# Cross attention and a mixture of experts on one core: two alternating accumulators for the experts' output, the choice's small tiles in PSUM, the second norm in four pieces

## The edit

The down products of even quads go to bank 4 and of odd quads to bank 7, and each is turned back into its own bank after the copy; loops take two quads at a time. An accumulation now waits for the output of two quads earlier (`out_made`), and the copy (`y_out`) comes behind `silu` of its block. The choice's `silu`, `marked` and `picked` tiles of all quads but the first lie in PSUM, beside the logits in bank 6; 1e-20 is added by a sum over three values; `split_route` follows `mark_experts` in block 4, and all pieces of the choice come behind the product of their block. The second norm of a quad is spread over blocks 3 to 6.

```diff
         taken = sb("taken", [P, 4, 8])
-        marked = sb("marked", [P, 4, EXPERTS + 8])
-        best_sum = sb("best_sum", [P, 4, 1])
-        best_inv = sb("best_inv", [P, 4, 1])
-        picked = sb("picked", [P, 4, EXPERTS])
+        first_marked = sb("first_marked", [P, 4, EXPERTS + 8])
+        best_sum = sb("best_sum", [P, 4])
+        best_inv = sb("best_inv", [P, 4])
+        first_picked = sb("first_picked", [P, 4, EXPERTS])
 
...
         out_sb = craw_flat[:, QT:2 * QT].rearrange("p (n d) -> p n d", n=4)
-        logit_fix, logit, logit_inv, logit_silu = [
+        logit_fix, logit, logit_inv, first_silu = [
             xn[:].rearrange("p k e -> p (k e)")[:, 64 * k:64 * k + 64].rearrange("p (t e) -> p t e", e=EXPERTS)
...
         route_t = probs[:, 1].rearrange("p h k -> p (h k)")[0:EXPERTS, 0:QT]
-        x2_bank, route_bank, y_bank = bank[6], bank[5], bank[4]
+        x2_bank, route_bank = bank[6], bank[5]
+
+        beside = lambda b, at, width: b[:, at:at + 4 * width].rearrange("p (t e) -> p t e", e=width)
+        silu_in = lambda b: beside(b, 64, EXPERTS) if b is not None else first_silu
+        marked_in = lambda b: beside(b, 128, EXPERTS + 8) if b is not None else first_marked[:]
+        picked_in = lambda b: beside(b, 256, EXPERTS) if b is not None else first_picked[:]
+        y_bank = [bank[4], bank[7]]
 
...
 
-            def down(quad, n):
+            def down(quad, odd, n, first=False):
                 if n == 0:
-                    at_least(pe, y_copied, quad)
-                    if isinstance(quad, int) and quad == 0:
-                        pe.wait_ge(x2_made, GROUPS)
+                    at_least(pe, out_made, quad - 1)
+                    if first:
                         pe.wait_ge(ffn_lo_made, 4)
-                if isinstance(quad, int) and quad == 0 and n == BLOCKS - 1:
+                if first and n == BLOCKS - 1:
                     pe.wait_ge(wd_filled, 2)
...
                 pe.wait_ge(*lo_made(quad, n))
-                last = three(acc[:], wd_hi[:, n, :], wd_lo[:, n, :], hid_hi[:, place(n)],
+                last = three(y_bank[odd][:], wd_hi[:, n, :], wd_lo[:, n, :], hid_hi[:, place(n)],
                              hid_lo[:, place(n)], start=(n == 0), stop=(n == BLOCKS - 1))
...
 
-            def turn_y(quad):
+            def turn_y(quad, odd):
                 pe.wait_ge(y_copied, quad + 1)
-                at_least(pe, out_made, quad)
                 for k in range(4):
-                    ins = nc.tensor.transpose(y_bank[:, k * P:(k + 1) * P], y_t[:, k * P:(k + 1) * P], ident[:])
+                    ins = nc.tensor.transpose(y_bank[odd][:, k * P:(k + 1) * P], y_t[:, k * P:(k + 1) * P], ident[:])
                 ins.then_inc(y_turned, 1)
 
-            def quad_body(quad, first, ahead):
+            def quad_body(quad, odd, ahead, first=False, second=False):
                 for n in range(BLOCKS):
...
                     if n >= LAG:
-                        down(quad, n - LAG)
+                        down(quad, odd, n - LAG, first)
                     elif not first:
-                        down(quad - 1, BLOCKS - LAG + n)
+                        down(quad - 1, 1 - odd, BLOCKS - LAG + n, second)
                     if n == 1 and ahead >= 1:
...
                     if n == LAG + 2 and not first:
-                        turn_y(quad - 1)
+                        turn_y(quad - 1, 1 - odd)
                     if n == 7 and ahead == 2:
-                        pe.wait_ge(logit_made, quad + 2)
                         turn_x2(quad + 2, x2_bank, xn2)
...
             pe.wait_ge(r_lo_made, 4 * PAIRS - 3)
-            quad_body(0, True, 2)
-            with pe.Fori(1, QUADS - 2) as quad:
-                quad_body(quad, False, 2)
-            quad_body(QUADS - 2, False, 1)
-            quad_body(QUADS - 1, False, 0)
+            quad_body(0, 0, 2, first=True)
+            quad_body(1, 1, 2, second=True)
+            with pe.Fori(1, QUADS // 2 - 1) as two:
+                quad_body(2 * two, 0, 2)
+                quad_body(2 * two + 1, 1, 2)
+            quad_body(QUADS - 2, 0, 1)
+            quad_body(QUADS - 1, 1, 0)
             for n in range(BLOCKS - LAG, BLOCKS):
-                down(QUADS - 1, n)
-            turn_y(QUADS - 1)
+                down(QUADS - 1, 1, n)
+            turn_y(QUADS - 1, 1)
 
...
 
-            def layer_norm2(quad, into):
-                act.wait_ge(rstd2_made, 2 * quad + 2)
-                if not isinstance(quad, int) or quad >= 2:
-                    act.wait_ge(x2t_done, quad)
-                for k in range(4):
+            def layer_norm2(quad, into, ks=range(4)):
+                if ks[0] == 0:
+                    act.wait_ge(rstd2_made, 2 * quad + 2)
+                    if not isinstance(quad, int) or quad >= 2:
+                        act.wait_ge(x2t_done, quad)
+                for k in ks:
                     last = nc.scalar.activation(into[:, k, :],
...
                                                 scale=rstd2[:, bass.ds(4 * quad + k, 1), :].rearrange("p a b -> p (a b)"))
-                last.then_inc(xn2_made, 1)
+                if ks[-1] == 3:
+                    last.then_inc(xn2_made, 1)
 
...
                         copy(x2_hi[:, 0, :], x2_f).then_inc(x2_hi_made, 1)
-                        logit_silus(0)
+                        logit_silus(0, None)
                     for j in range(4):
...
 
-            def logit_silus(quad):
+            def logit_silus(quad, home):
                 act.wait_ge(logit_made, quad + 1)
-                nc.scalar.activation(logit_silu[:], logit[:], ACT.Silu).then_inc(silu_of_logit, 1)
+                nc.scalar.activation(silu_in(home), logit[:], ACT.Silu).then_inc(silu_of_logit, 1)
 
...
 
-            def y_out(quad):
+            def y_out(quad, odd):
                 act.wait_ge(y_done, quad + 1)
-                copy(y_t, acc[:]).then_inc(y_copied, 1)
-
-            def quad_body(quad, first, ahead):
+                copy(y_t, y_bank[odd][:]).then_inc(y_copied, 1)
+
+            def quad_body(quad, odd, ahead, first=False):
                 for n in range(BLOCKS):
+                    silu(quad, n)
                     if n == LAG and not first:
-                        y_out(quad - 1)
-                    silu(quad, n)
+                        y_out(quad - 1, 1 - odd)
                     if first and n == 0:
...
                     if n == 2 and ahead >= 1:
-                        logit_silus(quad + 1)
+                        logit_silus(quad + 1, x2_bank)
                     if n == 6 and ahead >= 1:
                         route_out(quad + 1)
-                    if n == 5 and ahead == 2:
-                        layer_norm2(quad + 2, xn2)
+                    if n in (3, 4, 5, 6) and ahead == 2:
+                        layer_norm2(quad + 2, xn2, (n - 3,))
 
...
             route_out(0)
-            quad_body(0, True, 2)
-            with act.Fori(1, QUADS - 2) as quad:
-                quad_body(quad, False, 2)
-            quad_body(QUADS - 2, False, 1)
-            quad_body(QUADS - 1, False, 0)
+            quad_body(0, 0, 2, first=True)
+            quad_body(1, 1, 2)
+            with act.Fori(1, QUADS // 2 - 1) as two:
+                quad_body(2 * two, 0, 2)
+                quad_body(2 * two + 1, 1, 2)
+            quad_body(QUADS - 2, 0, 1)
+            quad_body(QUADS - 1, 1, 0)
             hid_high(QUADS - 1, BLOCKS - 1)
-            y_out(QUADS - 1)
+            y_out(QUADS - 1, 1)
 
...
                         dve.wait_ge(fill_made, 1)
-                        pick_experts(0)
-                        mark_experts(0)
-                        split_route(0)
+                        pick_experts(0, None)
+                        mark_experts(0, None)
+                        split_route(0, None)
                     if first and s < 3:
...
 
-            def pick_experts(quad):
+            def pick_experts(quad, home):
 
...
                 dve.wait_ge(logit_step, 2 * quad + 2)
-                real = score[:, :, 0:EXPERTS]
-                nc.vector.tensor_tensor(real, logit_silu[:], logit_inv[:], ALU.mult).then_inc(top_step, 1)
+                nc.vector.tensor_tensor(score[:, :, 0:EXPERTS], silu_in(home), logit_inv[:], ALU.mult
+                                        ).then_inc(top_step, 1)
                 wait_before(top_step, t0 + 1)
...
                 dve.wait_ge(top_step, t0 + 2)
+                nc.vector.memset(taken[:, :, 2:3], 1e-20).then_inc(top_step, 1)
+                dve.wait_ge(top_step, t0 + 3)
+                nc.vector.tensor_reduce(best_sum[:], taken[:, :, 0:3], AX_X, ALU.add).then_inc(top_step, 1)
+
+            def mark_experts(quad, home):
+                t0 = 8 * quad
+                marked = marked_in(home)
+                dve.wait_ge(top_step, t0 + 4)
                 nc.vector.memset(taken[:, :, 2:8], -1.0).then_inc(top_step, 1)
```

(57 more changed lines are left out.)

## The program it belongs to

```python
x = x + xattn(layernorm(x), ctx, ctx, mask, Wq, Wk, Wv, Wo, bo)  # 64 sequences x 64 tokens, d 128, 16 heads of 64
h = layernorm(x).reshape(-1, 128)                                # 4096 tokens

shared = silu(h @ ws_gate) * (h @ ws_up) @ ws_down               # 64 wide
scores = sigmoid(h @ gate_w.T)                                   # 16 experts
topk_w, topk_idx = top_k(scores, 2)
topk_w = topk_w / (topk_w.sum(-1, keepdims=True) + 1e-20) * 2.5
route = zeros((T, 16)).at[arange(T)[:, None], topk_idx].set(topk_w)
g = einsum('th,ehm->etm', h, w_gate)
u = einsum('th,ehm->etm', h, w_up)
eo = einsum('etm,emh->eth', silu(g) * u, w_down)
x = x + einsum('te,eth->th', route, eo) + shared
```

## The kernel as it stood

| | before |
|---|---|
| median of the timed runs, us | 545.99 |
| time of the profiled execution, us | 545.95 |
| its span, us | 544.2 |
| granted TensorE clock, mean | 0.997 |
| busy over the span: PE / DVE / POOL / ACT | 94% / 81% / 66% / 61% |
| DMA | 33.69 MB, 62 GB/s |
| from `score` to `score` of the next quad, mean us | 22.5 |

### Its profile

The page is one execution under the profiler, slowest core; times in us unless marked ns, Lnnn a source line. Parts: engine busy times, 40 slices in busy tenths (PEclk is TensorE's granted clock), DMA queues, the critical chain, the costliest instruction groups (busy, mean ns, idle before and its releaser), DMA issues.

```text
span 544.2 us, 11277 instructions
## 1 busy us (share of the span) xinstructions
PE 513.2 (94%) x3328; PEld 403.3 (74%) x3328; DVE 438.5 (81%) x990; ACT 334.2 (61%) x630; POOL 357.1 (66%) x350
## 2 busy tenths in 40 slices
PE   6989999999999999999999997897998989989986
PEld 4667788788788788788778775785776867768674
DVE  5699888888889789789789789849898678786854
ACT  3667666666666667667567576835674756647453
POOL 3546756755755766666656666537887877778784
PEclk9999999999999999999999998999999999999999
DMA  8141011011011011011010030022514225143251
GB/s 268 25 145 39 1 40 40 2 39 39 0 39 39 0 39 39 0 39 38 0 39 29 0 124 0 2 90 71 156 40 138 99 79 171 42 137 107 73 173 39
DMA packets 21000, 33.69 MB, mean 62 GB/s; under 512 B 3890, under 2 KB 8050, under 8 KB 20850
## 3 DMA queue, kind: packets, MB, share of 16 engines
q1 hardware_dynamic: 20080, 31.84, 18.7%
q10 hardware_dynamic: 898, 1.58, 0.9%
HBM read 31.04 MB, written 2.36 MB: 61 GB/s over the span
## 4 chain that ended last, share of the span: by engine, by line
PE 60%; POOL 12%; DVE 12%; issue 7%; ACT 5%; DMA 1%; POOLq 0%; ACTq 0%; DVEq 0%; SPq 0%
PE bank L480 12%; PE bank L481 11%; PE bank L482 11%; PE bank L521 10%; POOL keys L442 9%; PE bank L541 9%; PE bank L530 5%; POOL r_lo L447 2%; DVE keys L1256 2%; DVE r_lo L985 2%; ACT keys L937 1%; ACT r_hi L788 1%; DVE score L1215 1%; DMA keys<-in_wq 1%; ACT probs L856 1%
## 5 line engine op out<-in xcount | busy, mean ns | idle before, releaser
L442 POOL TENSOR_TENSOR keys<-keys 128x512 f32<-128x512 f32 x64 | 93.6, 1468 | 36.8 <-DVE keys L1256 34.7
L985 DVE TENSOR_TENSOR r_lo<-bank,r_hi 128x512 fp32r<-128x512 f32 (+1 forms) x135 | 84.4, 683 | 39.0 <-ACT r_hi L788 36.7
L379 POOL TENSOR_TENSOR probs<-probs,inv 128x512 f32<-128x512 f32 x62 | 64.4, 1060 | 71.7 <-DVE inv L1079 71.7
L788 ACT ACTIVATE r_hi<-bank 128x512 fp32r<-128x512 f32 (+1 forms) x135 | 70.1, 603 | 54.3 <-PE bank L541 54.3
L371 POOL TENSOR_TENSOR probs<-probs,row_max 128x512 f32<-128x512 f32 x62 | 64.7, 1044 | 41.5 <-DVE row_max L1063 41.5
L788 ACT ACTIVATE r_hi<-keys 128x512 fp32r<-128x512 f32 x64 | 40.3, 630 | 67.8 <-POOL keys L442 66.5
L480 PE MATMUL bank<-ct_hi,m_hi 128*128 128x256 f32 x256 | 76.0, 297 | 1.8 <-DVE m_lo L985 1.2
L788 ACT ACTIVATE keys<-bank 128x512 f32<-128x512 f32 x128 | 72.6, 590 | 7.8 <-PE bank L482 6.1
L480 PE MATMUL bank<-r_hi,b_hi 128*128 128x256 f32 x256 | 72.9, 285 | 0.1
L1256 DVE TENSOR_TENSOR keys<-bank,keys 128x512 f32<-128x512 f32 x64 | 43.9, 686 | 35.4 <-ACT keys L937 27.2
L481 PE MATMUL bank<-r_hi,b_lo 128*128 128x256 f32 x256 | 72.4, 283 | 0.0
(11 more groups left out here) (139 smaller groups left out, 1252.5 us busy)
## 6 DMA issues: line engine op xcount, KB each, us to landing
keys<-routes SPq DMA_DIRECT2D x128, 128.0 KB, 2.9
craw<-in_ctx SPq DMA_DIRECT2D x32, 128.0 KB, 2.8
ctr<-in_ctx_t SPq DMA_DIRECT2D x16, 128.0 KB, 2.3
xt<-in_x_t SPq DMA_DIRECT2D x16, 128.0 KB, 2.4
out_x<-craw SPq DMA_DIRECT2D x8, 256.0 KB, 2.8
xall<-in_x SPq DMA_DIRECT2D x1, 1536.0 KB, 6.9
keys<-in_w_gate SPq DMA_DIRECT2D x1, 576.0 KB, 3.4
keys<-in_wq SPq DMA_DIRECT2D x2, 256.0 KB, 4.0
```

The costliest lines, as they stand in the source:

```text
L379: nc.gpsimd.tensor_tensor(part, part, inv[:, 8 * half:8 * half + 8].unsqueeze(2).to_broadcast([P, 8, SEQ]), ALU.mult).then_inc(probs_made, 1)
L442: nc.gpsimd.tensor_tensor(at, at, ring[:, n, :], ALU.mult).then_inc(scaled, 1)
L788: copy = lambda dst, src: nc.scalar.activation(dst, src, ACT.Copy)
L985: sub = lambda dst, a, b: nc.vector.tensor_tensor(dst, a, b, ALU.subtract)
```

## A guess before measuring

TensorE was taken to set the pace in the experts' stage, so only its idle time could be won: 7.5 + 3.8 + 1.2 = 12.5 us, less 3 us, a gain of 9.5 us. Predicted 536.5 us, range 532.5 to 542.5.

## On the chip

The kernel now needs 2.4% less time.

The changed kernel takes 532.96 us (median of four runs, 532.54 to 535.05) against 546.68 us: a ratio of 0.9756, 95% interval 0.9724 to 0.9788, 13.7 us less. (546.68 us is the median of the kernel before with a fourth run; the forecast started from the 545.99 us of three.) The profiled executions have spans of 544.2 and 531.4 us at a granted clock of 0.997 and 0.996. Up to 350 us the two traces agree within 0.1 us of TensorE's busy time.

A forecast was written before the change was run, and what follows sets the result against it.

The forecast's parts named there:

- The second accumulator for 7.5 us: Experts' stage, quad changes: TensorE's seven waits for ScalarE's copy out of the only accumulator, 7.5 us, would go.
- VectorE's lateness for 3.8 us: Experts' stage: TensorE's six waits for VectorE's products, 3.8 us, read as VectorE late behind the choice's small tiles, would go.
- The route tile for 1.2 us: Between 360 and 544 us: 1.2 us of waiting for the route tile would go.
- The small tiles: VectorE's choice: operations take 0.22 us with a PSUM operand, 0.86 to 1.30 all in SBUF; over 2.5 us freed a quad.
- A quarter given back, on GpSimd's remainders: Experts' stage: with less slack on GpSimd's path, some waits return on its remainder; 3 us taken off the sum.
- The way it might have ended not faster: GpSimd's path already sets the rate; all but about 1 us returns as remainder waits, 545 us; within 0.5% 0.12, slower 0.04.

## Review

### Why the prediction held, and which of its steps failed

The forecast was 536.5 us (532.5 to 542.5), a gain of 9.5 us on 545.99; the measured time is 533.0 us, 0.5 us inside the lower end of the range, a gain of 13.7 us on 546.68. The main cause is that VectorE no longer comes late with the products of blocks 3 and 4.

**The main cause.** In the kernel before, the pieces of the choice stood ahead of the products, and four of their operations took 0.9 to 1.3 us each beside GpSimd's. One of them lay between the products of blocks 2 and 3 and two between those of 3 and 4, so that VectorE needed 3.8 and 3.7 us from one to the next, 7.5 us in all. TensorE needs these products to free a bank. With the pieces alone put behind the products, one accumulator and all tiles in SBUF, the 7.5 us became 5.0 and the kernel took 535.67 us (ratio 0.9803). With the tiles in PSUM and the pieces ahead, again one accumulator, they became about 4.6 and it took 531.46 us (ratio 0.9714); this kernel also had the norm in four pieces and the new sum of the choice, which were not tried by themselves there. With both cures and one accumulator it took 534.4 us (ratio 0.9767). Each cure is enough; they replace each other, they do not add.

**The second accumulator for 7.5 us: the step that failed.** The prediction took seven waits for the accumulator's copy, 7.5 us in all, as time won once they were gone. The two accumulators alone gave 546.66 us, ratio 1.0001 (0.9989 to 1.0013): nothing. The wait for VectorE's products grew from 3.8 to 10.1 us in that trace. With VectorE cured, the accumulator was worth 1.4 us by medians in the changed kernel, within its interval (a quad lasts 20.64 us without it and 20.65 with it), and 2.9 us with the pieces ahead. With the order alone changed the wait for the copy fell from 7.5 to 4.2 us without its being touched, so part of it was a consequence of the late products.

**VectorE's lateness for 3.8 us: right in kind, too small.** The prediction read the wait for the products as VectorE held up by the choice's small tiles, and that is the mechanism. But it priced it by the waits that named it. Cured alone, by the order, it gave about 11 us of 547. The 3.8 us were only what was left of the lateness after the wait for the copy had hidden most of it: two waits stood in one path, and the one met first got the larger share. In the kernel before, the first quad has no copy to wait for, and there TensorE waited 1.36 and 1.15 us for the products; in four later quads, behind a wait of 0.92 to 1.14 us for the copy, 0.32 to 0.33 us each.

**The route tile for 1.2 us: right.** No such wait stands in the changed kernel's trace; what it was worth in time was not measured by itself.

**The small tiles: right.** `picked` fell from 1.18 to 0.23 us, the route's operation from 1.31 to 0.22. `score` fell from 1.30 to 0.21, but in the changed kernel it no longer runs beside a GpSimd operation, and with its tiles in SBUF it took 0.21 us there too. What PSUM does for it shows where the pieces stand ahead of the products, at the same place beside GpSimd's operation. First the kernel before, then the changed kernel with the pieces ahead:

```profile
435.15 1.73 POOL L442 TENSOR_TENSOR keys<-keys 128x512 f32<-128x512 f32 x1
435.66 1.30 DVE L1215 TENSOR_TENSOR score<-xn 128x64 f32<-128x64 f32 x1
```

```profile
448.45 1.74 POOL L448 TENSOR_TENSOR keys<-keys 128x512 f32<-128x512 f32 x1
...
448.96 0.21 DVE L1223 TENSOR_TENSOR score<-bank,xn 128x64 f32<-128x64 f32 x1
```

Both start 0.51 us into GpSimd's operation. With both inputs in SBUF `score` ends 0.08 us after that operation, with one in PSUM 1.02 us before its end. The trace reads as an exclusive resource. The product, with one operand in PSUM, took 0.67 to 0.69 us in every kernel, GpSimd busy or not. The Trainium skill, "SBUF — State Buffer", section "SBUF: two separate sides", says the same: VectorE with two SBUF inputs and GpSimd reading SBUF share a port pair as an exclusive lock, and the later one blocks; by that rule, the trace agrees for the two-input operations. So "a PSUM operand" is one way out, and "not beside GpSimd" another, which the prediction did not see: the order itself shortened `score`.

**A quarter given back, on GpSimd's remainders: near in size, wrong in place.** Waits for remainders rose only from 0.8 to 1.8 us, both at the last quad. The new wait was 4.2 us for the norm's last piece: 1.8 us in the first quad and 2.4 us in five later ones. The 2.4 us come from the order: ScalarE waited 4.2 us in seven for the logits' fix, now behind the product of block 2, and everything behind it on ScalarE came later. With the fix alone put ahead of that product the kernel took 529.04 us (ratio 0.9658 against 0.9756, intervals apart) and the 2.4 us were gone. The 1.8 us of the first quad stayed; they were gone with the norm in one piece. With all pieces ahead it took 528.55 us. So the order, which cured VectorE's lateness, cost 4 to 5 us once the tiles in PSUM had cured it too.

**The total came near in part by luck.** The 7.5 us were put to the wrong cause, and they came in because the change cured VectorE as well. Two sizes were also too small, one on each side of the sum. The terms won were priced at 12.5 us, and the kernel with the tiles in PSUM, two accumulators and the pieces ahead gained 18 us (528.55 us, ratio 0.9665). The part given back was priced at 3 us, and the order cost 4 to 5. The waits named by their releasers sum to 12.5 us, while TensorE's starts show 16.7 us lost between the first and the last copy, so the named waits were only a part of what could be won.

**The way it might have ended not faster.** The prediction feared that GpSimd's path sets the pace and the won waits come back as waits for remainders. For the accumulator alone something like it happened in full, but the pace was VectorE's: the waits for its products grew by 6.3 us (3.8 to 10.1) and those for remainders by 1.3 (0.8 to 2.1), together about the 7.5 us that were taken away. GpSimd itself had waited 34.7 us for VectorE before, and 27.5 us in the changed kernel.

**What stays open.** Of the 11.7 us between the first and last copies, 9.9 us are found as gaps between TensorE's starts (16.7 less 6.8); the other 1.8 us were not pinned to an instruction. Whether the norm in four pieces is worth anything was not resolved: in one piece the kernel took 534.2 us with runs from 531.84 to 536.09, and with the pieces of the choice ahead it was not tried.

### What to carry to other kernels

When two waits of the busiest engine lie one behind the other in a loop, their sizes are no prices: the first one met hides the second, and taking it away alone may win nothing (here 7.5 us of waits for 0). Ask of each wait when the other releaser would have been ready, and look for the engine whose outputs come late over several steps. One long stretch between two outputs need not hurt: here 3.8 and 3.7 us one behind the other held TensorE, and a single one of 3.4 us did not. Small helper operations belong where they delay neither the engine's main output nor an in-order consumer of their own: the fix of the logits has one on ScalarE, so it goes ahead of the product, and the rest may stand on either side once it is short (529.04 us behind the products, 528.55 us ahead of them).

### What the runs showed of the hardware

VectorE's operations on 128x64 values with two tensor inputs cost 0.21 to 0.23 us, and when all of their operands lay in SBUF and they started within a GpSimd operation, they were stretched to about 0.08 us past its end, 1.1 to 1.35 us in most quads. For `score` with all operands in SBUF the position alone decided it. Size did not matter: in the kernel before, adding a constant to 128x4 values in SBUF took 0.86 us beside GpSimd and ended 0.03 us after its operation. Not every operation was caught: the reciprocal of 128x4 values that follows it, in SBUF too, took 0.18 us while GpSimd was busy. The time freed does not all stay free. VectorE's remainders (512 wide, all in SBUF):

```profile
L994 DVE TENSOR_TENSOR r_lo<-keys,r_hi 128x512 fp32r<-128x512 f32 x32 | 36.9, 1154 | 5.7 <-ACT r_hi L793 5.6
```

Their mean rose from 864 to 1154 ns, 9.2 us in all, as they meet GpSimd's operations in other places: alone one takes 0.68 us, and one that starts within the first 1.0 us of a GpSimd operation ends 0.55 us after it, in both kernels. VectorE's busy time fell by 16.8 us (438.5 to 421.7) where the four small operations of the choice alone had taken 32.6 us and their successors take 5.8.
